# Stage 1's products left of the diagonal for the last two chunks: from the first pass to the opening of the second

**Profile.** One profiled execution on the slowest core, in us unless ns is written; L12 is line 12 of the kernel. 1 busy time (PEld: TensorE's weight loads), 2 busy tenths in 40 slices (PEclk: granted clock), 3 DMA queues, 4 the chain that ended last, 5 costly groups with the idle time before them and its releaser, 6 DMA issues.

```text
span 2144.9 us, 34158 instructions
## 1 busy us (share of the span) xinstructions
PE 2106.8 (98%) x13652; PEld 1179.8 (55%) x13652; DVE 1189.4 (55%) x2478; ACT 515.2 (24%) x926; POOL 48.2 (2%) x115
## 2 busy tenths in 40 slices
PE   5999999999999999999999999999999999999998
PEld 5889999944445444444444444554444444444444
DVE  7888888745335334433754764574453354354356
ACT  7988877512002002101310100010010000010000
POOL 0000000000000000000000000000000000000000
PEclk9999999999999999999999999999999999999999
DMA  9999999746653763565466256466637736746793
GB/s 328 403 366 342 346 306 291 272 199 217 245 205 121 254 248 133 216 242 199 155 244 250 112 213 244 162 225 256 240 119 274 259 134 229 264 170 231 258 368 129
DMA packets 114332, 507.61 MB, mean 237 GB/s; under 512 B 12800, under 2 KB 18560, under 8 KB 70272
## 3 DMA queue, kind: packets, MB, share of 16 engines
q1 hardware_dynamic: 112256, 499.14, 63.9%
q0 software_dynamic: 1920, 6.29, 0.9%
HBM read 434.08 MB, written 71.30 MB: 236 GB/s over the span
## 4 chain that ended last, share of the span: by engine, by line
PE 93%; DVE 4%; ACT 2%; issue 1%; DMA 1%; SPq 0%; DVEq 0%; POOL 0%; ACTq 0%
PE bank L1147 27%; PE bank L1149 27%; PE bank L1148 27%; PE bank L1158 4%; PE bank L1252 2%; PE bank L1237 2%; DMA x_f<-x 1%; ACT ysum L608 1%; DVE y_part L843 1%; ACT blocks L640 0%; DVE blocks L809 0%; PE bank L1227 0%; DVE blocks L803 0%; PE bank L1222 0%; PE bank L1283 0%
## 5 line engine op out<-in xcount | busy, mean ns | idle before, releaser
L1147 PE MATMUL bank<-blocks,x_parts 128*128 128x512 f16 (+1 forms) x3836 | 1180.3, 322 | 12.3 <-DVE blocks L809 9.8
L1148 PE MATMUL bank<-blocks,x_parts 128*128 128x512 f16 (+1 forms) x3836 | 1180.3, 322 | 0.0
L1149 PE MATMUL bank<-blocks,x_parts 128*128 128x512 f16 (+1 forms) x3836 | 1179.7, 322 | 0.0
L843 DVE SCALAR_TENSOR_TENSOR y_part<-bank,x_undo,y_part 128x512 f32<-128x512 f32 x545 | 408.1, 749 | 668.2 <-PE bank L1149 667.3
L1147 PEld LDWEIGHTS bank<-blocks,x_parts 128*128 128x128 f16 x3836 | 375.6, 98 | 304.3 <-DVE x_parts L1046 10.2
L1149 PEld LDWEIGHTS bank<-blocks,x_parts 128*128 128x128 f16 x3836 | 375.7, 98 | 292.3
L1148 PEld LDWEIGHTS bank<-blocks,x_parts 128*128 128x128 f16 x3836 | 375.6, 98 | 292.0 <-issue 10.7
L809 DVE TENSOR_TENSOR blocks<-bank,blocks 128x512 f16<-128x512 f32 x256 | 171.7, 684 | 36.2 <-ACT blocks L640 34.2
L1158 PE MATMUL bank<-ident,blocks 128*128 128x128 f32 x1024 | 157.5, 278 | 14.6 <-DVE blocks L803 14.6
L661 ACT ACTIVATE z<-y_part,z_scale 128x512 f16<-128x512 f32 x48 | 34.6, 722 | 550.8 <-DVE y_part L843 429.0
L640 ACT ACTIVATE blocks<-bank 128x512 f16<-128x512 f32 x256 | 150.0, 596 | 55.6 <-PE bank L1158 52.2
(11 more groups left out here) (112 smaller groups left out, 907.4 us busy)
## 6 DMA issues: line engine op xcount, KB each, us to landing
blocks<-adjT SPq DMA_DIRECT2D x343, 1024.0 KB, 4.8
blocks<-adj SPq DMA_DIRECT2D x128, 512.0 KB, 6.4
adjT<-blocks SPq DMA_DIRECT2D x256, 256.0 KB, 5.9
x_f<-x POOLq DMA_DIRECT2D x16, 256.0 KB, 5.0
x<-x_f POOLq DMA_DIRECT2D x8, 256.0 KB, 3.7
result<-x_f SPq DMA_DIRECT2D x8, 256.0 KB, 4.4
mat<-mats SPq DMA_DIRECT2D x1, 512.0 KB, 6.6
mat<-mats SPq DMA_DIRECT2D x1, 192.0 KB, 5.1
```

The costliest lines, as they stand in the source:

```text
L843: nc.vector.scalar_tensor_tensor(y_part[:, i, :], src, x_undo[:, s % 2, c:c + 1], y_part[:, i, :], ALU.mult, ALU.add).then_inc(s_evict, 1)
L1147: nc.tensor.matmul(to, x_parts[:, s % 2, k, 0, :], head, start=start, stop=False)
L1148: nc.tensor.matmul(to, x_parts[:, s % 2, k, 0, :], tail, start=False, stop=False)
L1149: return nc.tensor.matmul(to, x_parts[:, s % 2, k, 1, :], head, start=False, stop=stop)
```

**Starting point.**

- time, median of 3 runs: 2148.21 us (2146.23 to 2149.6)
- the profiled execution's own time: 2146.69 us
- its span in the profile: 2144.9 us
- TensorE matmul busy: 2106.8 us (98%)
- TensorE weight load busy: 1179.8 us (55%)
- VectorE busy: 1189.4 us (55%)
- ScalarE busy: 515.2 us (24%)
- granted TensorE clock, mean: 0.997
- loads of split blocks: 343, of 1024 KB each

**Task.**

```python
u = x
for _ in range(3):                       # the last u is not used
    v = mlp(adj @ u, uv_W1, uv_b1, uv_W2, uv_b2, uv_W3, uv_b3)
    u = mlp(adj @ v, vu_W1, ...)
x = layernorm(x + v)
a_ = alpha * adj + (1 - alpha) * eye     # conv1
x = layernorm(x + relu((a_ / a_.sum(1)) @ x @ W.T + b))
x = layernorm(x + (x @ Wself.T + (adj @ x) @ Wneigh.T + b))          # conv2
h = relu(adj @ (f1[:, None] * (adj @ (x @ W1))))
x = layernorm(x + adj @ (f2[:, None] * (adj @ (h @ W2))))
```

**Change tried.** The products of stage 1 for the blocks (6, 0) to (6, 4) and (7, 0) to (7, 5) are no longer computed by pieces in the first pass. They are computed by whole blocks, of which each is loaded from HBM, ahead of all other products of the second pass. The sum for chunk 6 starts in `y_part` with the held block (6, 5), that for chunk 7 with its first product in the second pass.

```diff
+LATER = 6
@@ triangle
-    order = []
+    def left(p):
+        return [(s, p, c) for c in range(p + 2, CHUNKS)] if s == 1 and p < CHUNKS - LATER else []
+
+    order = left(1) + left(0)
@@ first_sweep
-        for c in range(0, i - 1, REGIONS):
+        for c in range(0, i - 1 if i < LATER else 0, REGIONS):
             fills.append(("regions", t, range(c, min(c + REGIONS, i - 1))))
@@ lay_out
-        v.first = (v.s, v.i) not in touched and v.s > 1
+        v.first = (v.s, v.i) not in touched and (v.s > 1 or v.i == CHUNKS - 1)
@@ VectorE, add_held
-                add_whole(n, gathered[n % 2][:, :], 1, i, c, c == 0)
+                add_whole(n, gathered[n % 2][:, :], 1, i, c, c == (0 if i < LATER else i - 1))
@@ TensorE, first pass
-                    if q < i - 1:
+                    if q < i - 1 and i < LATER:
                         ...
                         region(t, q)
```

**After the run.** New time over old: 1.0024, so close to no change.

The kernel takes 2153.0 us (median of 12 runs, 2151.01 to 2154.73) against 2148.07 us of the kernel before (12 runs on the same chip): ratio 1.0024, 95% interval 1.0016 to 1.0031. That is 4.9 us slower. The rest, 4.4 us, is the change.

What follows compares the result with a forecast made beforehand. The prediction took TensorE as the limit in the first pass's last two chunks, busy all the time from 307 to 427 us. It summed -0.9 us for width and +2.5 us lost to 2150 us, range 2146 to 2156.

Steps and rivals of the forecast that it cites:

- The width gives 0.9 us: Moved products: 44 groups of twelve 128-column matmuls take 29.4 us, 11 groups of twelve 512-column ones 28.5; width gives only 0.9.
- The shorter pass runs into equal loads of three engines: Chunk 6, first pass: TensorE about 46.6 us, ScalarE 46.9, VectorE 46.4, equally loaded as in 60 to 102 us; 2 to 3 us lost.
- Chunk 7 loses little: Last chunk of the first pass: TensorE would need 44 us against 38.9 and 37.1, so little is lost.
- No starvation in the opening, and nothing won there: Second pass's opening: 11 more 1 MB blocks, four fetched before, the rest about 2.6 us each, a product's pace; no starvation expected.
- The way named to a slower end: Chunks 6 and 7 stay near 49 us, held by ScalarE, VectorE and transfers; some 20 of 29.4 us saved, about 2157 us.

**Why the prediction was nearly right in the time, and what it mis-sized.**

The change made the kernel 4.9 us slower (2153.0 against 2148.07 us, ratio 1.0024, interval 1.0016 to 1.0031). The main cause: the products cost TensorE almost the same in their new place (28.5 us) as in the old one (29.4 us), but the first pass became only 24.4 us shorter, because without them TensorE has to wait in the last two chunks: 3.7 us for ScalarE and VectorE, which set the pace there, and 1.3 us for VectorE to empty the bank with the sum of the chunk before, once in each chunk, a wait that a group of narrow products had covered. With the work taken out of the pass and not put back, the kernel took 2123.86 us, 24.2 us less than before and not 29.4. With ScalarE and VectorE both relieved in these chunks the changed kernel took 2148.37 us, as before the change (ratio 1.0002), and of TensorE's waits in these chunks only the 1.3 us were left.

- **The width gives 0.9 us: right.** The forecast priced twelve narrow matmuls at 0.67 us and twelve wide ones at 2.59 us by the spacing of their starts. The 11 wide groups put back cost 29.1 us by the difference of two runs, near the 28.5 us of that price. The Trainium skill (TensorE: Matmul & The Clock Gate, "Wait — 56ns, not 53.3ns?") gives 55.6 and 215.7 ns from start to start for 128 and 512 columns; the trace agrees, with 0.67 us / 12 = 56 ns and 1.94 us / 9 = 216 ns. The Trainium skill (TensorE: Matmul & The Clock Gate, Back-to-back issue gap) gives about 81 and 131 ns for streams in which each matmul loads weights; the stream here does so and shows 56 and 216, so the measurement decides against it. By those figures the move would have saved 528 x 81 - 132 x 131 ns, an estimate of 25.5 us.
- **The shorter pass runs into equal loads of three engines: right in kind, half the size.** The forecast expected 2 to 3 us lost in the first of the two chunks (chunk 6) and little in the second (chunk 7), 2.5 in its sum; 5.0 us were lost, by TensorE's own marks 2.2 in chunk 6 and 2.8 in chunk 7. This is the term that was mis-sized. For chunk 6 the size came out partly by luck. It was taken from an early chunk in which TensorE idled 3.7 of 42 us, which would be 4.1 of chunk 6's 46.6 us, and 2 to 3 was set without a reason. And 0.65 of the 2.2 us is the wait for the bank, which the forecast didn't have: it asked what the narrow products cost, but not what they covered.
- **Busy time hides waits.** In the last two chunks after the change busy time shows 2.5 us idle (93.64 - 91.12), while counting matmuls by their spacing shows 5.0. The forecast read its early chunk by busy time too.
- **Chunk 7 loses little: wrong.** It lost 2.8 of 15.4 us, more than chunk 6. On average ScalarE and VectorE had room there, 36.6 and 40.4 us of work in 44.9 us. But the waits bunch: the chain of waits leaves TensorE from 388.21 to 394.68 us, where the work for the next stage's input, once per chunk, comes on top of the pieces, as it does in chunk 6. By averages over a chunk this could not be seen.
- **No starvation in the opening, and nothing won there: right.** TensorE issued 155 matmuls in 33 us, 0.213 us each, while the transfers moved 421 GB/s. The 11 products cost 29.1 us by the difference of two runs against 28.5 us of matmuls.
- **The way named to a slower end** was that ScalarE, VectorE and the transfers hold both chunks near 49 us, at 2157 us. It came about by half: of the 29.4 us 5.0 were not given back, where that way had some 9 (20 of 29.4 saved), and the transfers had no part in it.

So the sum was -0.9 + 5.0 = 4.1 us by the trace instead of -0.9 + 2.5, and 4.9 measured. The time lies in the stated range, but beyond the 0.2% to which the forecast gave 0.71; 0.22 stood on slower.

What stays open: how the 3.7 us divide between the two engines. Relieving ScalarE alone shortened the two chunks by 1.25 us, VectorE alone by 1.65 us, both by 3.74 us, more than the sum. Moving VectorE's one-off matrix work out of chunk 6 into the two chunks ahead hardly helped (2152.47 us for the whole kernel), which fits a handing-over in small pieces between full engines, but the order of the pieces wasn't varied. The 1.3 us of the two waits for the bank are read from the starts of matmuls; no run put a covering product back. The last 0.8 us between 4.1 and 4.9 lie within the interval.

**What to carry to other kernels.**

Work taken from a saturated engine gave back only the distance to the next engine's load here, and, as three engines hand pieces to each other, less than that: compare busy times of the others with the new length of the stretch. Here VectorE at 91% and ScalarE at 88% of chunk 6's new length, and at 90% and 81% of chunk 7's, cost 3.7 us beside the two waits. Ask also which waits the work covered where it stood; here that was 1.3 us. Work that fills such a stretch is worth more there than its own time shows; the narrower form, 128 columns instead of 512, cost only 0.9 us in 29.4 here. Judge waits of TensorE by the starts of its matmuls, not by its busy time.

**What the runs showed that was not expected.**

VectorE's scaling of 128 x 1024 float32 takes 1271 ns when it also accumulates the row sum, and 745 ns without it; these are the rows of the kernel after and of the one with VectorE relieved, by groups of shapes:

```profile
L807 DVE TENSOR_SCALAR_CACHE_REDUCE blocks<-blocks,row_scale 128x1024 f32<-128x1024 f32 x24 | 30.5, 1271 | 0.0
```

```profile
L808 DVE TENSOR_SCALAR blocks<-blocks,row_scale 128x1024 f32<-128x1024 f32 x23 | 17.1, 745 | 0.0
```

And relieving both engines gave more (3.74 us) than the two reliefs one by one (1.25 and 1.65 us), which fits two engines that are nearly equally full, where the other one holds the chunks when one is relieved.
